# Two of VectorE's four sums of project-out placed between convolution steps

## What was changed

In ordinary slots (`not last`) the first sum now follows the state update of chunk 2, ahead of the second convolution step of ct = 1, the second sum stands between its second and third steps, and only the sums of tiles 2 and 3 stay behind all of them. In the last slot of a batch the order is the one of before. Nothing is changed on the other engines.

```diff
                 conv(1, (1,))
                 carry_of(2)
                 next_state(2)
-                if last and not more:
+                if not last:
+                    add_out(0)
+                elif not more:
                     add_out(1)
-                conv(1, (2, 3))
+                conv(1, (2,))
+                if not last:
+                    add_out(1)
+                conv(1, (3,))
                 next_rows(4, 5)
                 if more:
                     add_out(1)
                 if not last:
-                    for t in range(CPB):
+                    for t in range(2, CPB):
                         add_out(t)
                 next_stats(1)
                 carry_of(3)
```

## The program it belongs to

```
x = x + 0.5 * ffn(layernorm(x))
x = x + mamba2(layernorm(x))
x = x + 0.5 * ffn(layernorm(x))

# mamba2: 64 heads of 64, state 128, d_inner 4096
proj = h @ W_in.T                      # z, xBC, dt
xBC  = silu(causal_conv4(xBC) + conv_b)
y    = chunked state-space scan over (x * dt, B, C) + D_param * x
g    = y * silu(z)
gn   = g * rsqrt(mean(g * g) + eps) * norm_w
out  = gn @ W_out.T
```

## Baseline

| what | value |
|---|---|
| time, median of 3 runs | 2458.02 us (2457.31 to 2462.36) |
| time of the profiled execution | 2474.68 us |
| span in its trace | 2472.8 us |
| TensorE matmul busy | 2208.7 us (89%) |
| VectorE busy | 1504.0 us (61%) |
| ScalarE busy | 1432.4 us (58%) |
| GpSimd busy | 1373.4 us (56%) |
| TensorE idle before the project-out matmul of line 2044 | 96.2 us, of it 92.0 us released by VectorE's sum of line 1719 |

### Its profile

The page is one execution under the profiler, slowest core; times in us unless marked ns, Lnnn a source line. Parts: engine busy times, 40 slices in busy tenths (PEclk is TensorE's granted clock), DMA queues, the critical chain, the costliest instruction groups (busy, mean ns, idle before and its releaser), DMA issues. The chain is left out here.

```text
span 2472.8 us, 42980 instructions
## 1 busy us (share of the span) xinstructions
PE 2208.7 (89%) x11718; PEld 1764.7 (71%) x11718; DVE 1504.0 (61%) x2954; ACT 1432.4 (58%) x2961; POOL 1373.4 (56%) x1242
## 2 busy tenths in 40 slices
PE   5899977799999999999888999999999998589997
PEld 3687755677777777777666777777777776367775
DVE  6422276566667666766866666666666666742225
ACT  5133325776767676767556677676767674513331
POOL 2876341665656565656426656565656564287723
PEclk8999988999999999999988999999999999699998
DMA  8665341433333333333213323433343331266545
GB/s 336 238 188 162 125 125 56 115 98 81 102 101 94 84 98 106 89 89 88 68 36 110 98 81 101 103 92 86 95 107 90 89 80 39 70 242 188 162 136 167
DMA packets 204904, 285.32 MB, mean 115 GB/s; under 512 B 16288, under 2 KB 148458, under 8 KB 204816
## 3 DMA queue, kind: packets, MB, share of 16 engines
q1 hardware_dynamic: 185936, 219.18, 30.6%
q0 software_dynamic: 18880, 65.02, 8.4%
HBM read 225.43 MB, written 58.72 MB: 115 GB/s over the span
## 5 line engine op out<-in xcount | busy, mean ns | idle before, releaser
L2010 PE MATMUL mamba_p_proj<-mamba_xt_lo,mamba_in_hi 128*128 128x512 f32 x1056 | 457.8, 434 | 1.7 <-DVE mamba_bc L1688 1.2
L1688 DVE SCALAR_TENSOR_TENSOR mamba_xs<-mamba_p_proj,mamba_taps,mamba_xs 128x511 f32<-128x511 f32 (+2 forms) x384 | 286.0, 745 | 264.4 <-ACT mamba_xs L1437 251.5
L2012 PE MATMUL mamba_p_proj<-mamba_xt_hi,mamba_in_lo 128*128 128x512 f32 x1056 | 417.3, 395 | 0.0
L2011 PE MATMUL mamba_p_proj<-mamba_xt_hi,mamba_in_hi 128*128 128x512 f32 x1056 | 414.8, 393 | 0.0
L1310 POOL TENSOR_TENSOR mamba_xend<-mamba_xdt,mamba_to_end_g 128x512 f32<-128x512 f32 x128 | 134.1, 1047 | 426.9 <-DVE mamba_xdt L1748 369.5
L1316 POOL TENSOR_TENSOR mamba_mix<-mamba_mix,mamba_scores 128x512 f32<-128x512 f32 x256 | 324.9, 1290 | 15.8 <-ACT mamba_mix L1503 15.8
L1499 ACT ACTIVATE mamba_mix<-mamba_cum_l,mamba_cum_g 128x128 f32<-128x128 f32 x1024 | 324.6, 388 | 4.3 <-PE mamba_p_y L2118 1.0
L2044 PE MATMUL mamba_p_out<-mamba_out_lo,mamba_g_hi 128*128 128x512 f32 x512 | 234.1, 457 | 96.2 <-DVE mamba_total L1719 92.0
L1719 DVE TENSOR_TENSOR mamba_total<-mamba_p_out,mamba_total 128x512 f32<-128x512 f32 x256 | 170.5, 685 | 149.6 <-PE mamba_p_out L2046 149.6
L1457 ACT ACTIVATE mamba_zs<-mamba_p_proj 128x512 f32<-128x512 f32 x128 | 76.5, 598 | 313.7 <-PE mamba_p_proj L2012 313.7
L2012 PEld LDWEIGHTS mamba_p_proj<-mamba_xt_hi,mamba_in_lo 128*128 128x128 f32 x1056 | 200.1, 189 | 46.8
(11 more groups left out here) (338 smaller groups left out, 5199.7 us busy)
## 6 DMA issues: line engine op xcount, KB each, us to landing
mamba_cum_l<-mamba_cum_rows SPq DMA_DIRECT2D x128, 512.0 KB, 5.3
mamba_rise<-mamba_exp_rows SPq DMA_DIRECT2D x256, 128.0 KB, 3.4
ffn_xs<-slots_in SPq DMA_DIRECT2D x78, 256.0 KB, 2.7
slots_out<-ffn_y SPq DMA_DIRECT2D x78, 256.0 KB
mamba_raw_x<-in_t SPq DMA_DIRECT2D x34, 512.0 KB, 4.5
mamba_raw_z<-in_t SPq DMA_DIRECT2D x32, 512.0 KB, 5.3
mamba_raw_out<-out_t SPq DMA_DIRECT2D x32, 512.0 KB, 4.7
slots_out<-ffn_xs SPq DMA_DIRECT2D x1, 9984.0 KB
```

Source lines behind the costliest of these rows:

```text
L1688: dve.scalar_tensor_tensor(dst[:, i:BLK], p_proj[:, ct, 0:BLK - i], tap[:, 0, j:j + 1], dst[:, i:BLK], ALU.mult, ALU.add).then_inc(s_conv, 1)
L2010: pe.matmul(bank, in_hi[:, piece, kk, :], xt_lo[:, kk, c], start=(kk == 0), stop=False)
L2011: pe.matmul(bank, in_hi[:, piece, kk, :], xt_hi[:, kk, c], start=False, stop=False)
L2012: last = pe.matmul(bank, in_lo[:, piece, kk, :], xt_hi[:, kk, c], start=False, stop=(kk == KT - 1))
```

## A guess before measuring

TensorE was taken to set the middle phase's pace, waiting 92.0 us for VectorE's sums; less 60 times about 0.05 us that stay, 2458 - 89 = 2369 us. Predicted 2368 us, range 2354 to 2396.

## Timing with the edit

Change in run time: -4.4%.

The kernel with the change took 2352.15 us (median of 4 runs, 2345.88 to 2354.26), the kernel before 2458.97 us (2457.31 to 2462.36): a ratio of 0.956, 95% interval 0.9538 to 0.9581. Run again later beside other kernels it took 2351.05 us.

A forecast was written before the change was run, and what follows sets the result against it.

The forecast's parts named there:

- TensorE bounds the phase, and nothing else takes over in the shorter slot: Middle phase: TensorE sets the pace, its only large wait 92.0 us for VectorE's sums; another chain may take over a part.
- The convolution, forecast to end 1.3 us later: VectorE's convolution ends near 653.3 us, 1.3 us later; TensorE reads the result over 4 us after that.
- The first sum ends before TensorE wants the third tile: Project-out: first sum moves to about 649.8 us, ends near 650.4 us, so the third tile, 1.95 us idle before, starts at once.
- The second sum follows one step later, so the fourth tile waits 0.1 us at most, 3 us in all: Project-out: second sum starts near 651.4 us, ends near 652.1 us; fourth tile waits 0.1 us at most, 60 times about 0.05 us.
- At each wait the restart costs 0.15 us more than shown, up to 9 us: TensorE's matmul pipeline restart after each wait costs about 0.15 us beyond the idle time shown; up to 9 us more gain.
- The granted clock: Named only in the strongest way to end slower: the shorter step might leave the clock worse; no gain in the sum.
- the prediction's case for ending slower: Shorter step leaves late convolution or granted clock worse, 60 steps each pay over 1.7 us, 2468 us; chance of slower 0.02.

## Looking back

### Why the prediction was right in kind and too small

The kernel took 2352.15 us, 106.8 us less than before, where 90 us less was forecast. A slot below is one half of one group of heads; 60 of the 64 slots are ordinary ones, which the change touches, and in every second of these VectorE also convolves the few tokens at the seam between two halves.

The main cause of the measured 106.8 us is the one forecast: TensorE, which sets the pace of the middle phase, no longer stands still before project-out's third tile until VectorE has finished two convolution steps. The waits for the sums fell from 92.0 to 18.5 us. But the gain had a second part that was not forecast. In the kernel before, TensorE's granted clock fell to half for some 3 us behind 19 of these pauses; with the change no such fall is left in the ordinary slots, and that is worth about 30 us.

- *TensorE bounds the phase, and nothing else takes over in the shorter slot.* Right. TensorE was busy for 661 of 670 us afterwards (before, 630), and with the last waits removed too, for 665 of 670. The convolution, forecast to end 1.3 us later, ended 2.5 us later in the slot looked at (4.85 us behind the end of the state update instead of 2.33); even so, TensorE never waited for it in the ordinary slots.
- *The first sum ends before TensorE wants the third tile.* Right: no wait is left in front of it.
- *The second sum follows one step later, so the fourth tile waits 0.1 us at most, 3 us in all.* This failed in half of the slots. Where the next half has a seam, a two-column instruction stands between convolution step and sum. It took 1.2 us instead of the 0.2 us that it takes alone, because it stood still until a 1.3 us GpSimd instruction had ended: 30 waits, mostly of 0.6 to 0.7 us, 18.5 us in all. The forecast had next to no time for it, although in the kernel before it already took 0.53 us in the slot that was read. With the sum placed ahead of this instruction the waits were gone and the kernel took 2320.7 us, 30 us less than with the change as made; with GpSimd's instructions halved and VectorE's order kept it took 2337.8 us.
- *At each wait the restart costs 0.15 us more than shown, up to 9 us.* It was set beside the sum instead of into it. Two rows of the trace give 0.28 us per pause, since the second matmul behind the pause is late as well. The number of pauses fell by 30, which makes 8.4 us, if every pause costs the same.
- *The granted clock* stood in the forecast only as a risk of ending slower, and its gain was put at nothing. This is the step that failed and put the result outside the range. In the kernel before, TensorE's clock fell from 2.4 to 1.2 GHz shortly after 19 of the 29 pauses of about 2 us, at 1.56 us each, 29.6 us in all. It showed in rows that were at hand: the mean duration of project-out's matmuls (419 ns, against 393 ns for the same shape in the projections) and a granted clock of 0.98 in the ordinary slots. That the pauses cause it was shown by the kernel before with four otherwise useless matmuls in each of its 2 us pauses: 2427.7 us against 2460.8 us, with no half-clock stretch, although VectorE's order was as before and the third tile still had to wait for its late sum.

The terms together: 73.5 us of waits, 8.4 us of restarts, 29.6 us of clock, 111.5 us. The middle phases of the two traces differ by 114.9 us, the timed runs by 106.8 us. The 4.7 us between the sum and the timed gain are not explained; runs of the changed kernel alone spread over 13.6 us (2340.7 to 2354.3). In the prediction's case for ending slower, 60 steps that each pay over 1.7 us on top of 2369 us make over 2471 us, not its 2468; the forecast does not rest on it.

A theory that fell on the way: that the number of long pauses sets the number of half-clock stretches. With the new order only in the slots without seam steps, the 29 long pauses of the other slots stayed but only 4 stretches, and the kernel took 2396.6 us, where 2421 had been expected. With additional matmuls to set the distance from one pause to the next, the stretches numbered 4, 8, 19, 24 and 3 at 47.55, 48.25, 48.95, 49.9 and 51.3 us. So a long pause makes the fall possible, and when it comes decides. What exactly decides was not settled.

The fastest version is the change with the second sum in front of the seam instruction, 2320.7 us: 5.6% below the kernel before and 1.3% below the change as made.

### What to carry to other kernels

When a pause of the bounding engine is removed, price it by its shown idle time, by the slower start behind it, and by the clock: compare the mean duration of the same matmul shape inside and outside the region with pauses. If it is longer inside, as here with 419 against 393 ns, some of that difference can be part of the gain. A small VectorE instruction with all operands in SBUF, just in front of something urgent, can last until GpSimd's instruction ends (here 1.2 us instead of 0.2), so put the urgent one first; and before changing the path to cure a clock that falls, try a few throwaway matmuls in the pause, since here they alone brought 33 us.

### What the runs showed of the hardware

- TensorE's granted clock fell to half, for some 3 us, beginning 0 to 1.5 us after pauses of 1.94 to 2.3 us, in 19 of 29 cases in the kernel before; its 30 pauses of 0.8 to 1.1 us were never followed by it. The fall depends on more than the pause's length: it followed 3 to 24 of 29 pauses of the same lengths (1.94 to 2.3 us), according to their spacing. The Trainium skill (TensorE: Matmul & The Clock Gate, Part 1) says that the gate watches TensorE's activity in a free-running way, not started by the kernel; the dependence on the spacing agrees with that, and does not prove it.
- A VectorE instruction on two columns, both tensors in SBUF, lasted 0.21 us alone and up to 1.25 us beside GpSimd, ending within 0.02 us of the end of a GpSimd instruction in the kernel after (28 of 28). Shorter GpSimd instructions are no sure cure: one such instruction on three columns lasted 2.29 us while four halved ones ran. The Trainium skill (SBUF — State Buffer, section "SBUF: two separate sides") says that VectorE and GpSimd share a pair of ports by an exclusive lock, which a VectorE instruction with two SBUF inputs needs and which is held for a whole instruction. The traces agree: with halved GpSimd instructions (0.73 us) it lasted 0.82 us in the slot looked at, instead of 1.19 us.
- VectorE's large convolution steps, which read PSUM and SBUF, kept their 0.73 to 0.75 us in the kernel after beside the same GpSimd instructions.
